# Layer 1 feed-forward: twisted state by DMA swaps instead of TensorE products and updates, coupling in two fused steps

## The edit

The product with the signed permutation, its copies by ScalarE, and the updates of the twisted state go. Instead SyncE issues, for each chunk and cycle, two DMA transfers that write the lower 64 partitions of the state to the upper 64 of `vT` and the other way round. The sign that the twist has per partition is a column (`swap_sign`) multiplied into the scale. The coupling becomes two fused steps of VectorE for each chunk: (tanh + a/b) x swapped state, and then that x (b x sign) + state, with a guard that keeps b from being zero. ScalarE no longer makes the coupling of the half r = 0. Seven small steps on one column are added to VectorE's preparation of the net's weights during the attention before it. In the loop, the warming products go from 3 and 2 to 2 and 1.

```diff
--- before.py
+++ after.py
...
@@ -118,6 +119,11 @@
         cpl_a1 = sb("cpl_a1", [P, 1])
         cpl_a = sb("cpl_a", [P, 1])
         cpl_b = sb("cpl_b", [P, 1])
+        step_raw = sb("step_raw", [P, 1])
+        step_abs = sb("step_abs", [P, 1])
+        step_tiny = sb("step_tiny", [P, 1])
+        step_inv = sb("step_inv", [P, 1])
+        step_signed = sb("step_signed", [P, 1])
         wqkv1 = sb("wqkv1", [P, 3, P])
         bqkv1 = sb("bqkv1", [P, 3])
         bv1_b = sb("bv1_b", [P, P])
@@ -167,9 +173,7 @@
         q1T = qT
         a1 = scores[:, 0, :].rearrange("p (r u t) -> p r u t", r=2, u=2)
         th = scores[:, 1, :].rearrange("p (r u t) -> p r u t", r=2, u=2)
-        cpl = band[:, 0:2, :].rearrange("p b t -> p (b t)").bitcast(F32).rearrange("p (r u t) -> p r u t", r=2, u=2)
         gain = band[:, 2:4, :].rearrange("p b t -> p (b t)").bitcast(F32).rearrange("p (r u t) -> p r u t", r=2, u=2)
-        loss = sign[:, 0, :, :].rearrange("p b t -> p (b t)").bitcast(F32).rearrange("p (r u t) -> p r u t", r=2, u=2)
         a2 = sb("a2", [P, 2, C])
         a3 = sb("a3", [2 * H3, 2, C])
 
@@ -261,13 +265,10 @@
         z_psum = [sem(f"z_psum{r}") for r in range(2)]
         th_ready = [sem(f"th_ready{r}") for r in range(2)]
         y_ready = [sem(f"y_ready{r}") for r in range(2)]
-        tw_psum = sem("tw_psum")
-        tw_ready = sem("tw_ready")
+        swap_ready = [sem(f"swap_ready{n}") for n in range(G)]
         ctx_ready = sem("ctx_ready")
         gc_psum = sem("gc_psum")
         gc_ready = sem("gc_ready")
-        cpl_ready = sem("cpl_ready")
-        cpl_lost = sem("cpl_lost")
         scalars_ready = sem("scalars_ready")
         res_saved = sem("res_saved")
         gain_ready = sem("gain_ready")
...
@@ -389,6 +389,20 @@
             sp.wait_ge(consts_ready, 1)
             for u in range(2):
                 sp.dma_start(w3s[u * H2:(u + 1) * H2, u * H3:(u + 1) * H3], cn_w3).then_inc(ld_ffn0, 16)
+            def swap_halves(cyc, n):
+                a, b = slice(0, P // 2), slice(P // 2, P)
+                t = slice(n * C, (n + 1) * C)
+                sp.dma_start(vT[a, t], ybuf[b, cyc, t]).then_inc(swap_ready[n], 16)
+                sp.dma_start(vT[b, t], ybuf[a, cyc, t]).then_inc(swap_ready[n], 16)
+
+            for n in range(G):
+                sp.wait_ge(side_ready, QKV_JOBS + n + 1)
+                swap_halves(0, n)
+            for cyc in range(1, CYCLES):
+                for r in (1, 0):
+                    for u in range(2):
+                        sp.wait_ge(y_ready[r], cyc * 2 + (u + 1))
+                        swap_halves(cyc, chunk_of(r, u))
             for g in range(G):
                 sp.wait_ge(out_ready, g + 1)
                 sp.dma_start(out_t[:, g * TPC:(g + 1) * TPC, :],
@@ -429,16 +443,16 @@
             for g in range(G):
                 ln_rstd(0, g)
             pool.memset(w3s[:, :], 0.0)
-            pool.memset(twist[:, :], 0.0)
+            pool.memset(half_sign[:, :], 1.0)
             for e in range(EXPERTS):
                 pool.memset(tie_rank[:, :, e:e + 1], float(EXPERTS - e))
             pool.memset(expert_sel[:, :, :, :], 0.0).then_inc(pool_chain, 1)
             pool.wait_ge(pool_chain, 3 + G)
 
-            for j0, src, sgn in ((0, 64, 1.0), (32, 96, -1.0), (64, 0, -1.0), (96, 32, 1.0)):
-                pool.affine_select(out=twist[:, j0:j0 + 32], in_=twist[:, j0:j0 + 32],
-                                   compare_op=ALU.not_equal, fill=sgn, base=-src,
-                                   pattern=[[-1, 32]], channel_multiplier=1)
+            for n in range(2):
+                pool.affine_select(out=half_sign[:, n:n + 1], in_=half_sign[:, n:n + 1],
+                                   compare_op=ALU.is_ge, fill=-1.0, base=31 + 64 * n,
+                                   pattern=[[0, 1]], channel_multiplier=-1)
             pool.affine_select(out=expert_sel[:, :, :, :], in_=expert_sel[:, :, :, :],
                                compare_op=ALU.not_equal, fill=1.0, base=0,
                                pattern=[[-2, TPC], [-1, 2], [0, 64]],
@@ -575,10 +589,6 @@
                 for j in tiles_ahead(i):
                     exp_tile(j)
 
-            def fetch_twisted(k):
-                act.wait_ge(tw_psum, k + 1)
-                nc.scalar.activation(vT[:, k * C:(k + 1) * C], bank[TWIST_BANK[k]], ACT.Copy).then_inc(tw_ready, 1)
-
             def gelu1(r, u, cyc):
                 act.wait_ge(h1_psum[r], cyc * 2 + (u + 1))
                 nc.scalar.activation(a1[:, r, u, :], bank[2 * r + u], ACT.Gelu, bias=cb1[:, :])\
@@ -599,13 +609,9 @@
                     nc.scalar.activation(th[:, r, u, :], bank[(6, 2)[r] + u], ACT.Tanh, bias=cb4h[:, :], scale=0.5)\
                       .then_inc(th_ready[r], 1)
 
-            fetch_twisted(0)
-            fetch_twisted(1)
             gelu1(1, 0, 0)
             gelu1(1, 1, 0)
-            fetch_twisted(2)
             fetch_side(T + 3)
-            fetch_twisted(3)
             gelu1(0, 0, 0)
             gelu2(1, 0)
             act.wait_ge(gc_psum, 1)
@@ -619,25 +625,13 @@
             nc.scalar.activation(g_th[:, :], bank[CONTEXT_BANK][:, 0:1], ACT.Tanh, bias=gb3h[:, :], scale=0.5)\
               .then_inc(gc_ready, 1)
 
-            def couple_z0(cyc):
-                for u in range(2):
-                    act.wait_ge(z_psum[0], cyc * 2 + (u + 1))
-                    nc.scalar.activation(th[:, 0, u, :], bank[6 + u], ACT.Tanh, bias=cb4h[:, :], scale=0.5)\
-                      .then_inc(th_ready[0], 1)
-                    act.wait_ge(th_ready[0], 2 * cyc + (u + 1))
-                    if cyc >= 1:
-                        act.wait_ge(cpl_lost, cyc)
-                    nc.scalar.activation(cpl[:, 0, u, :], th[:, 0, u, :], ACT.Identity, bias=cpl_a[:, :],
-                                         scale=cpl_b[:, :]).then_inc(cpl_ready, 1)
-
             def cycle_act(cyc):
                 gelu3(1, cyc)
                 gelu2(0, cyc)
                 tanh_z(1, cyc)
                 gelu3(0, cyc)
-                couple_z0(cyc)
-
-            act.wait_ge(scalars_ready, 1)
+                tanh_z(0, cyc)
+
             for cyc in range(CYCLES - 1):
                 cycle_act(cyc)
                 for r, u in ((1, 0), (1, 1), (0, 0)):
@@ -876,7 +870,15 @@
                 nc.vector.tensor_scalar(g3b[:, :], ones[0:H3, :], g3s[:, :], None, ALU.mult)
                 nc.vector.tensor_scalar(cb4h[:, :], cb4[:, :], 0.5, None, ALU.mult)
                 nc.vector.tensor_scalar(gb3h[:, :], gb3s[:, :], 0.5, None, ALU.mult)
-                nc.vector.tensor_scalar(cpl_b[:, :], arange[:, :], 0.3, None, ALU.mult)
+                dve.wait_ge(consts_ready, 1)
+                nc.vector.tensor_tensor(swap_sign[:, :], half_sign[:, 0:1], half_sign[:, 1:2], ALU.mult)
+                link(nc.vector.tensor_scalar(step_raw[:, :], arange[:, :], 0.3, None, ALU.mult))
+                link(nc.vector.scalar_tensor_tensor(out=step_abs[:, :], in0=step_raw[:, :], scalar=-1.0,
+                                                    in1=step_raw[:, :], op0=ALU.mult, op1=ALU.max))
+                link(nc.vector.tensor_scalar(step_tiny[:, :], step_abs[:, :], 1e-20, 1e-20, ALU.is_lt, ALU.mult))
+                link(nc.vector.tensor_tensor(cpl_b[:, :], step_raw[:, :], step_tiny[:, :], ALU.add))
+                nc.vector.reciprocal(step_inv[:, :], cpl_b[:, :])
+                nc.vector.tensor_tensor(step_signed[:, :], cpl_b[:, :], swap_sign[:, :], ALU.mult)
                 dve.wait_ge(ld_l1, 96)
                 nc.vector.tensor_scalar(bv1_b[:, :], ones[:, :], bqkv1[:, 2:3], None, ALU.mult)\
                   .then_inc(ffn_w_ready, 1)
@@ -971,69 +973,38 @@
             dve.wait_ge(gc_ready, 3)
             link(nc.vector.tensor_scalar(cpl_a0[:, :], g_th[:, :], 0.7, None, ALU.mult))
             link(nc.vector.tensor_scalar(cpl_a1[:, :], cpl_a0[:, :], arange[:, :], None, ALU.mult))
-            nc.vector.tensor_scalar(cpl_a[:, :], cpl_a1[:, :], 0.1, None, ALU.add).then_inc(scalars_ready, 1)
+            nc.vector.tensor_scalar(cpl_a[:, :], cpl_a1[:, :], 0.1, step_inv[:, :], ALU.add, ALU.mult)\
+              .then_inc(scalars_ready, 1)
             dve.wait_ge(scalars_ready, 1)
             base = links[0]
-            dve.wait_ge(tw_ready, G)
-
-
-
-            def coupling(r, u, cyc):
+
+            def coupled(r, u, cyc):
+                n = chunk_of(r, u)
                 dve.wait_ge(th_ready[r], cyc * 2 + (u + 1))
-                nc.vector.tensor_scalar(cpl[:, r, u, :], th[:, r, u, :], cpl_b[:, :], cpl_a[:, :],
-                                        ALU.mult, ALU.add).then_inc(dve_chain, 1)
+                dve.wait_ge(swap_ready[n], 32 * (cyc + 1))
+                return nc.vector.scalar_tensor_tensor(out=gain[:, r, u, :], in0=th[:, r, u, :], scalar=cpl_a[:, :],
+                                                      in1=vT[:, n * C:(n + 1) * C], op0=ALU.add, op1=ALU.mult)
 
             def state(i, k):
```

(71 more changed lines are left out.)

## What the kernel has to compute

```python
def _twist(x):
    o_r, o_i, p_r, p_i = jnp.split(x, 4, axis=-1)
    return jnp.concatenate([p_r, -p_i, -o_r, o_i], axis=-1)
gf = _global_net(x.mean(axis=1, keepdims=True), ...)        # one number per sequence
out = x
for _ in range(3):
    tf = _coupling_net(out, ...)                            # 128 -> 128 -> 64 -> 32 -> 1, gelu, sigmoid
    combined = 0.7 * gf + 0.3 * tf
    coupling = 0.1 + adaptive_range * (combined - 0.5) * 2.0
    out = out + coupling * _twist(out)
```

## Baseline

| | |
|---|---|
| median of 3 executions | 374.47 us (373.1 to 375.89) |
| profiled execution | 376.04 us, span 374.2 us |
| mean granted TensorE clock | 0.991 |
| TensorE matmul busy | 349.5 us (93%) |
| VectorE busy | 289.2 us (77%) |
| ScalarE busy | 233.8 us (62%) |
| feed-forward part of layer 1 | about 111 to 166 us of the span |

### One profiled run, no edit

How to read it: one execution, slowest core, us unless ns; L and a number is a source line. 1 busy time by engine, 2 the same in 40 slices (tenths; PEclk the granted TensorE clock), 3 DMA queues, 4 the chain that set the end, 5 groups by cost and what they waited for, 6 DMA issues and landing times.

```text
span 374.2 us, 5736 instructions
## 1 busy us (share of the span) xinstructions
PE 349.5 (93%) x2039; PEld 248.5 (66%) x2039; DVE 289.2 (77%) x633; ACT 233.8 (62%) x327; POOL 64.6 (17%) x108
## 2 busy tenths in 40 slices
PE   0899999999998999996969999999999999999996
PEld 0576868778783423683537777777777778885655
DVE  3759787677754499674798999899989998639763
ACT  1354434334317587656596888888888888656461
POOL 3470010010001000046023000413242214001000
PEclk9999999999999999999997999999999999999999
DMA  5500000000000000000000000000000000000101
GB/s 171 161 3 2 0 3 1 2 0 2 0 2 0 1 0 2 1 0 2 0 0 2 1 2 0 0 0 0 0 0 0 0 0 2 0 2 1 30 28 57
DMA packets 10101, 4.44 MB, mean 12 GB/s; under 512 B 4056, under 2 KB 9952, under 8 KB 10080
## 3 DMA queue, kind: packets, MB, share of 16 engines
q1 hardware_dynamic: 9360, 4.10, 3.9%
q10 hardware_dynamic: 720, 0.07, 0.2%
HBM read 3.12 MB, written 1.05 MB: 11 GB/s over the span
## 4 chain that ended last, share of the span: by engine, by line
PE 80%; DVE 10%; ACT 7%; DMA 1%; issue 1%; POOL 0%; DVEq 0%
PE b L1529 15%; PE sc L1511 13%; PE b L1316 8%; PE turn L1520 7%; PE sc L1291 7%; PE sc L1570 3%; PE turn L1587 2%; PE b L1587 2%; DVE nrm L811 2%; PE turn L1303 2%; PE sc L1357 2%; PE b L1303 2%; PE turn L1381 2%; PE turn L1264 1%; PE b L1570 1%; DVE ybuf L1000 1%
## 5 line engine op out<-in xcount | busy, mean ns | idle before, releaser
L1529 PE MATMUL b<-v,pT 128*128 128x128 f32 x512 | 64.2, 280 | 0.0
L1529 PEld LDWEIGHTS b<-v,pT 128*128 128x128 f32 x512 | 61.4, 196 | 0.6 <-issue 0.5
L1064 DVE TENSOR_SCALAR band<-scores 128x2048 uint8<-128x2048 f32 (+1 forms) x51 | 56.8, 1170 | 2.7 <-ACT scores L660 2.7
L1511 PE MATMUL sc<-ybuf,qbuf 128*128 128x512 f32 x120 | 54.4, 596 | 0.0
L660 ACT ACTIVATE scores<-sc 128x1024 f32<-128x1024 f32 x32 | 32.7, 1024 | 20.0 <-PE sc L1511 17.0
L1520 PEld LDWEIGHTS turn<-ident,probs 128*128 128x128 f32 x256 | 30.1, 144 | 11.9 <-issue 7.4
L1520 PE MATMUL turn<-ident,probs 128*128 128x128 f32 x256 | 34.3, 278 | 3.3 <-ACT pT L714 1.6
L1316 PE MATMUL b<-v,pT 128*128 128x128 f32 x272 | 36.3, 280 | 1.0 <-DVE pT L907 0.9
L1511 PEld LDWEIGHTS sc<-ybuf,qbuf 128*128 128x128 f32 x120 | 22.1, 193 | 22.8 <-issue 22.8
L714 ACT ACTIVATE pT<-turn 128x1024 f32<-128x1024 f32 x32 | 32.7, 1022 | 6.1 <-PE turn L1520 6.1
L1116 DVE CUSTOM_DVE_ANT_0 probs<-mult,scores 128x2048 f32<-128x2048 uint8 x16 | 36.4, 2274 | 0.0
(11 more groups left out here) (271 smaller groups left out, 607.4 us busy)
## 6 DMA issues: line engine op xcount, KB each, us to landing
xres<-in_L_attn_x SPq DMA_DIRECT2D x4, 256.0 KB, 7.9
out<-xres SPq DMA_DIRECT2D x4, 256.0 KB, 2.3
wmod<-in_L_wmod SPq DMA_DIRECT2D x2, 192.0 KB, 5.5
wmod<-in_L_wmod SPq DMA_DIRECT2D x1, 384.0 KB, 7.9
wfc_raw<-in_L_ffn_w_fc SPq DMA_DIRECT2D x4, 64.0 KB
wpr_raw<-in_L_ffn_w_proj SPq DMA_DIRECT2D x1, 256.0 KB
wqkv<-in_L_attn_W_qkv SPq DMA_DIRECT2D x1, 192.0 KB, 4.3
wqkv_raw<-in_L_attn_Wq SPq DMA_DIRECT2D x1, 64.0 KB, 3.3
```

What stands on the lines that cost most here:

```text
L1064: last = nc.vector.tensor_scalar(steps8[:, k, a:b], scores[:, u, a:b], BAND_EDGES[k] / SCALE1, float(BAND_FLIPS[k]), ALU.is_ge, ALU.mult)
L1511: last = mm(bank[c], qbuf[:, u, :], kT[:, c * C:(c + 1) * C], start=True, stop=True)
L1529: last = mm(bank[6 + u][:, 0:P], pT[:, k // TPC, k % TPC, :], v[:, k, :], start=(k == 0), stop=(k == T - 1))
```

## A guess before measuring

No single engine bounds: layer 1's feed-forward is a relay between TensorE, ScalarE and VectorE. Gains 1.1 (start) + 1.8 (coupling) - 0.3 (added steps) = 2.6 us of 374.5, so about 371.8 us, between 369.3 and 374.5.

## Measured

New time over old: 1.0184, so slower.

| | before | after |
|---|---|---|
| median | 375.18 us (373.09 to 376.39, 6 runs) | 382.34 us (380.47 to 384.33, 6 runs) |
| ratio, 95% interval | 1 | 1.0184 (1.0145 to 1.0223) |
| profiled execution, its span | 376.04, 374.2 us | 380.92, 378.7 us |
| mean granted TensorE clock | 0.991 | 0.982 |

The change costs about 7 us. Executions of one and the same kernel differ by 3 to 4 us here, with the mean granted clock that each of them got; the lowest times, 373.09 and 380.47, differ by 7.4 us.

A forecast was written before the change was run, and what follows sets the result against it.

The forecast's parts named there:

- the one on what the change adds: Added work: the swaps should hide, and seven small VectorE steps in the attention may cost some 0.3 us.
- The step on the start: Feed-forward start: without the last twist product and its copy, the second net layer starts about 1.1 us sooner.
- The step on the coupling: Cycles 0 and 1: fewer VectorE steps give the second half's first chunk its new state 0.9 us sooner, twice.
- the fused step: Coupling on VectorE: two fused steps per chunk, of about 0.7 us each.
- The step on the swaps: Feed-forward cycles: 256 KB swaps, wanted about 10 us after the state is written, should hide; a like store took 2.3 us.
- The prediction's way to a loss: Three cycles: four queued swaps take over 10 us each, tanh waits 3 us per cycle, near 380 us; slower: 0.10.
- The seven small steps of VectorE: Attention before the feed-forward part: these added steps may cost some 0.3 us.

## Looking back

### Why the prediction was wrong

It forecast 371.8 us, a gain of 2.6 us (374.5 less 2.6 is 371.9); the kernel took 382.34 us against 375.18, a ratio of 1.0184 (1.0145 to 1.0223).

**The main cause, which the prediction did not have at all: a select and three additions of GpSimd hold up one step of VectorE, 90 us ahead of the feed-forward part.** The step of the prediction that failed is the one on what the change adds. It counted the swaps and VectorE's seven small steps during the attention, and put at nothing, without a reason, what goes from GpSimd's list of constants: it did not ask when GpSimd's next work then starts. The four selects that filled the twist matrix had held back a select on `expert_sel` and four additions to the residual until VectorE had done its twelve normalizing steps. Without them, that select starts at 20.34 us instead of 20.74, just behind the start of the eleventh step, and the additions follow at 20.98 instead of 21.38. That one step takes 4.50 us instead of 0.34, and the attention starts 4.2 us later (4.49 with a load that landed 0.3 us later in that execution). With the old selects given back to GpSimd, unused, the changed kernel took 376.33 us, ratio 0.9996 to the kernel before. With nothing of the change, and only the four selects behind the additions, the kernel before took 381.25 us, ratio 1.0183. One reproduces the loss, the other takes it away. Which of GpSimd's instructions catches the step is shown by a third kernel, the changed one with the additions made to wait for the norms: there the same step still stood for 0.83 us and ended with the select, and the kernel took 378.32 us.

That the two engines meet at a port is not shown by these runs; they show when one stands while the other works. The Trainium skill, SBUF — State Buffer, section Who interferes with whom, says that GpSimd and a VectorE instruction that uses two ports (a tensor_scalar within SBUF may be one) share a pair of SBUF ports, and that whoever holds it blocks the other for the whole instruction. The trace agrees in kind: the blocked line is a tensor_scalar from SBUF to SBUF, and it ends 0.09 us after GpSimd's stop at 24.67 us. In length it differs: the step stood through four instructions of GpSimd, not one. The profile before had shown the conflict as well, in a place that the change does not touch: four such steps took 3.42 us while three additions of GpSimd ran for 3.72, and a group of four took 1.09 us without them:

```profile
167.25 1.09 DVE L811 TENSOR_SCALAR nrm<-xres,mv,rstd 128x128 f32<-128x128 f32 x4
169.88 3.42 DVE L811 TENSOR_SCALAR nrm<-xres,mv,rstd 128x128 f32<-128x128 f32 x4 [1.54 <-ACT xres L651]
```
```profile
169.23 3.72 POOL L479 TENSOR_TENSOR xres<-xres,add_row 128x512 f32<-128x512 f32 x3
```

The durations of those four steps (minimum, median, maximum in ns; first and last start):

```profile
L811 DVE TENSOR_SCALAR nrm<-xres,mv,rstd x4: 334/1004/1311, 169.9 to 173.0; 128x128 f32<-128x128 f32 x4
```

Here VectorE did get one step between two additions: the steps took 0.71, 1.31, 1.30 and 0.33 us, and each of the first three ended 0.08 to 0.09 us after an addition did.

**The second part of that loss is TensorE's clock.** While the norm is blocked, TensorE is busy for 2.27 of 5 us, and from 25 to 30 us its granted clock is 0.50, the lower of its levels (1.2 instead of 2.4 GHz): two products take 2.07 us instead of 1.12, the next two 1.28 instead of 0.65. That is 2 us (4.49 us late at the first maximum, 6.48 at the third tile's). In the two experiments on the selects both parts came and went together. Another kernel separates them: with the selects kept and the small steps moved, no norm took over 0.96 us, but in its profiled execution the clock fell to 0.50 there anyway, and the third tile's maximum came 1.7 us later than in the kernel with the selects kept alone (28.57 against 26.85). So the blocked norm is not the only way to lose this clock, but every execution of the changed kernel had a mean granted clock of 0.982 or less, against 0.982 to 0.999 with the selects given back.

**The step on the start (1.1 us sooner without the last twist product and its copy): the mechanism was right, but the other three products had a second use, and in the profiled execution this step came out as a loss.** They filled TensorE's wait for the last chunk of the state. Without them it is busy for 1.91 of 5 us there, and the clock is 0.51 in the 5 us that follow. From the scaling of the last tile to the first product of the third layer it took 12.03 us before and 13.55 us after: a loss of 1.5 us. With the selects kept, the seven small steps moved and three unread products put back in their places, the clock stayed at 1.00 and it took 11.02 us, 1.0 us less than before: the gain that was forecast. The same kernel without these products took 13.87 us, so it is the products that do it. The prediction wrote that the clock "is granted in full now", and priced only the warming products in the loop, not those that the change removed under another name. The Trainium skill, TensorE: Matmul & The Clock Gate, section What's actually happening, says that the clock is halved by default and that activity releases it; by that rule, the changed kernel's trace agrees in both places.

**The step on the coupling (0.9 us less, twice): right in kind, somewhat large.** The chain product of cycle 1 came 0.8 us nearer to the third layer's first product (8.45 instead of 9.25 us), and that of cycle 2 follows it in 11.58 us instead of 12.30: 1.5 us in all instead of 1.8. The term that was off is the fused step, 0.75 us for 512 columns where 0.7 was taken. As forecast, the fused step of the second half now waits for the tanh, not for VectorE's earlier chunks.

**The step on the swaps: right.** They land 2.3 us after issue (median), and VectorE's idle time shows no wait for one. Without them the kernel took 382.24 us (377.45 to 384.23, 4 runs) against 382.34, and from the scaling of the attention's last tile to the first product of cycle 1 it took 22.11 us against 22.00. The prediction's way to a loss, swaps of over 10 us that end near 380 us, lies close to the 382.34 us measured by coincidence alone.

**The seven small steps of VectorE: 1.0 us where 0.3 was taken.** Four of them wait for the one before, and VectorE is on the chain at that place. With them moved, the chain there took 5.17 instead of 6.14 us. The time could not confirm it: with the selects kept and the steps moved the kernel took 374.84 us against 374.53 of the kernel before, ratio 1.0000 (0.9965 to 1.0034).

The terms add up within what the executions allow. With the blocked norm away, the remaining ones are +1.5 (start), -1.5 (coupling) and +1.0 (small steps), about +1 us; the ratio was 0.9996 (0.9947 to 1.0046), the medians 1.8 us apart. With the steps moved and TensorE kept busy they are -1.0 and -1.5, thus -2.5 us; that kernel took 372.96 us against 374.53, ratio 0.9964 (0.9928 to 1.0000), and the lowest times, 370.72 and 373.06, differ by 2.3 us. Those two executions had a mean granted clock of 0.999 and 1.000; the lowest of the kernel with the selects kept alone, 372.13 us, had 0.999. So a gain near the 2.6 us forecast shows between executions that kept their clock, and 1.6 us of it between the medians, with an interval that reaches to no gain. The change as made hides it behind 6.5 us lost at the start of the attention (4.5 by the blocked norm and the load, 2 by the clock), 1.0 us of small steps, and a clock at the start of the feed-forward part that makes a loss of 1.5 us out of a gain of 1.0.

Left open: with the additions made to wait for the norms, 0.5 us of the conflict was left, but the kernel took 378.32 us, 2 us more than with the selects kept. Its profiled execution had a granted clock of 0.69 from 20 to 25 us; it was also the fastest of the five (375.6 us), so it does not show what the others lost. Open too is why one step stood through several of GpSimd's instructions in one place, while in the other the steps got on one by one.

### What to carry to other kernels

- Setup work taken from an engine that nobody waits for moves what that engine does next. Before a constant of GpSimd is dropped, look at which instruction of GpSimd then starts earlier, a small select as much as a long addition, and whether VectorE runs a tensor_scalar within SBUF at that time; a margin of 0.2 us (20.53 to 20.74 in the kernel before) is luck. A wait can make the order safe, but it has to stand ahead of the first instruction that can meet the step: placed ahead of the additions alone, it left 0.5 us of the conflict. A wait ahead of the select was not run.
- A product whose result is off the chain may still keep TensorE's clock up through a wait. When one goes, look at the granted clock of the stretch behind it, not only at the chain.
- When a change's loss appears ahead of the code that it touches, compare the start times of the same piece of work in both traces from the front: the first jump names the place.

### What was not expected of the hardware

- In the first layer VectorE's blocked step did not get its turn between GpSimd's instructions. It stood for 4.50 us, through a select of 0.66 us and three additions of 3.69 us in all, back to back, and went on only when GpSimd had to wait. Three kernels showed the same (4503, 4500 and 4494 ns). In the second layer of the same kernels, beside additions just as close to each other, one step got through after each addition (0.71, 1.31 and 1.30 us in the kernel before).
- A fused step with two SBUF inputs takes 747 ns for 128 x 512 (L985), where the plain sum of two inputs takes 691 ns (L1000 in the kernel before).
- Two kernels with the same TensorE work had it busy for 1.31 and 1.32 us of the 2 us from 18 to 20 us; in the profiled execution of one the clock then fell to 0.50, in that of the other it stayed at 1.00.
